# A recommender tower on one core: operand stack, squares and second layer reordered; squares of the first five blocks unsplit

### What does this kernel compute?

```python
e = stack([tbl_f[ids[:, f]] for f in range(39)], axis=1)        # (512, 39, 16)
x0 = h = e
for W in (W0, W1):                                              # (128, 39*39), (128, 39*128)
    h = einsum('bfd,bqd,hfq->bhd', x0, h, W.reshape(128, 39, -1))
    outs.append(h)
z = concatenate(outs, axis=1).sum(axis=2)                       # (512, 256)
h = maximum(concatenate([z, dense_ctx], axis=1) @ W_top1 + b_top1, 0)
h = maximum(h @ W_top2 + b_top2, 0)
y = h @ W_top3                                                  # (512, 1)
```

### Which lines change?

- VectorE makes the stack of block n+1 in step n, between the second half's products and their low parts; before, it made the stack of block n+2 at the end of step n.
- TensorE places the third operand of the next block at the end of a step, behind the squares, and the first two behind the first layer's low parts. The second layer's 13 matmuls of a step run in one piece at the end, where before they ran as 6, 2 and 5. The squares' matmul stays behind the rows; the MLP's second layer goes to the end and its last layer one step later.
- For blocks 0 to 4 the squares are multiplied in float32 with weights of their own, so that ScalarE's rounding and VectorE's split of them are left out.
- The waits for the second layer's and the MLP's weights move from the start to their first use. ScalarE makes the second part of block 2's rows before it copies the turned h1. The warming matmuls run in steps 1 to 3 instead of 1 to 4, on another wait and another bank.

```diff
@@ VectorE
             def split_squares(n):
-                dve.wait_ge(squares_ready, 2 * (n + 1))
+                if n < EXACT_BLOCKS:
+                    return
+                dve.wait_ge(squares_ready, 2 * (n + 1) - EXACT_BLOCKS)
...
                 multiply(n, k, 1, False)
                 if first:
                     take_rest(n + 1, k + 1, False)
-                if first:
                     take_third(n + 1, k + 1)
+                if more:
                     stack_parts(n + 1, k + 1, False)
                 take_lo(n, 1, False)
...
                 if more > 1:
                     take_third(n + 2, k + 2)
-                    stack_parts(n + 2, k + 2, False)
...
+            nc.vector.tensor_scalar(w0_squares[:], w0_ab_sb[:, TILES, :], masks_sb[:, PER_TILE + 2:PER_TILE + 3], None,
+                                    ALU.mult).then_inc(w0_step, 1)
@@ ScalarE
             def square(n, k, first):
-                if not first:
-                    act.wait_ge(squares_split, n)
+                if 0 < n <= EXACT_BLOCKS:
+                    act.wait_ge(h1_done, n)
+                elif n:
+                    act.wait_ge(squares_split, n - EXACT_BLOCKS)
...
             def square_hi(n, k, first):
-                if not first:
-                    act.wait_ge(h1_done, n)
+                if n < EXACT_BLOCKS:
+                    return
+                act.wait_ge(h1_done, n)
...
                 square(n, k, False)
-                take_h1t(n - 1)
                 if first:
                     take_second(n + 1, k + 1)
+                take_h1t(n - 1)
+                if c and k % CHUNK_BLOCKS == 1:
+                    keep_y(c - 1)
                 take_hi(n, 1, False)
...
                 keep_h1(n, False)
-                if mlp:
-                    keep_y(c)
...
-            act.wait_ge(top_loaded, 5 * DMAS_IN)
             for n in range(EARLY, BLOCKS):
+                if n == DENSE_STEP:
+                    act.wait_ge(top_loaded, 5 * DMAS_IN)
@@ TensorE
             def layer_squares(n):
-                pe.wait_ge(squares_split, n + 1)
-                nc.tensor.matmul(h1_ps[:], w0_hi[:, TILES, :], squares_hl[:],
-                                 start=False, stop=True).then_inc(h1_done, 1)
+                if n < EXACT_BLOCKS:
+                    pe.wait_ge(squares_ready, n + 1)
+                    nc.tensor.matmul(h1_ps[:], w0_squares[:], squares[:],
+                                     start=False, stop=True).then_inc(h1_done, 1)
+                else:
+                    pe.wait_ge(squares_split, n + 1 - EXACT_BLOCKS)
+                    nc.tensor.matmul(h1_ps[:], w0_hi[:, TILES, :], squares_hl[:],
+                                     start=False, stop=True).then_inc(h1_done, 1)
...
                 if fields[0] == 0:
+                    if c == 0:
+                        pe.wait_ge(w1_loaded, DMAS_IN)
...
                 if half == 0:
+                    if c == 0:
+                        pe.wait_ge(top_loaded, 5 * DMAS_IN)
...
-                def some_z2(i):
-                    if c is not None and phase:
-                        first = (phase - 1) * Z2_CUTS[-1]
-                        z2(c, range(first + Z2_CUTS[i], first + Z2_CUTS[i + 1]))
-
                 first = n == EARLY
                 if first:
                     layer_hi(n, 0, False)
-                else:
-                    place_outer(n, k, 1, False)
                 if mlp:
                     top1(c, 0)
-                some_z2(0)
                 turn(n - 1, n + 1)
-                if not last and not first:
-                    place_outer(n + 1, k + 1, 0, False)
+                if c and phase == 1:
+                    top3(c - 1)
                 if not first:
                     layer_hi(n, 0, False)
                 layer_lo(n, 0)
-                if first:
+                if not last:
                     place_outer(n + 1, k + 1, 0, False)
-                if not last:
                     place_middle(n + 1, k + 1, False)
...
-                        some_z2(1)
                     else:
                         if not last:
                             place_rows(n + 1, k + 1)
-                        if mlp:
-                            for m in range(M2):
-                                top2(c, m)
-                        some_z2(2)
 
                 sum_over_d(n - 1, k - 1, between)
                 layer_squares(n)
-                if n <= CHUNK_BLOCKS:
-
-                    pe.wait_ge(product_ready, 4 * (n + 1))
-                    keep_warm(5, outer_ps[:, 2, :])
+                if not last:
+                    place_outer(n + 1, k + 1, 1, False)
+                if n < CHUNK_BLOCKS:
+                    pe.wait_ge(sums_ready, SUMS * (n - 1) + 3)
+                    keep_warm(5, sums_ps[:, 0, :])
                 if mlp:
-                    top3(c)
+                    for m in range(M2):
+                        top2(c, m)
+                elif c is not None:
+                    z2(c, range((phase - 1) * FIELDS // 3, phase * FIELDS // 3))
...
-            pe.wait_ge(w0_step, 4)
+            pe.wait_ge(w0_step, 5)
...
-            pe.wait_ge(w1_loaded, DMAS_IN)
-            pe.wait_ge(top_loaded, 5 * DMAS_IN)
```

More of the change, by code:

```diff
@@ L59 @@
 TOP1_HALVES = (range(0, M1 // 2), range(M1 // 2, M1))
-Z2_CUTS = (0, 6, 8, FIELDS // 3)
 EARLY = 1
@@ L143, in dlrm_cin_tower @@
         products_lo = [sb(f"products_lo{i}", [P, PER_HALF, COLS], F32R) for i in range(2)]
+        w0_squares = sb("w0_squares", [P, H], F32)
         squares = sb("squares", [P, COLS], F32)
@@ L147, in dlrm_cin_tower @@
         h1t = sb("h1t", [P, GROUPS, H], F32)
-        masks_sb = sb("masks_sb", [P, PER_TILE + 2], F32)
+        masks_sb = sb("masks_sb", [P, PER_TILE + 3], F32)
         diag = [sb(f"diag{i}", [P, PER_TILE, GROUPS * SLOTS], F32) for i in range(2)]
@@ L1196 @@
     assert len(done) == PAIRS
-    masks = np.zeros((P, PER_TILE + 2), np.float32)
+    masks = np.zeros((P, PER_TILE + 3), np.float32)
     for r in range(P):
@@ L1203 @@
         masks[r, PER_TILE + 1] = -1.0 if kind == "weights_lo" else 0.0
+        masks[r, PER_TILE + 2] = 1.0 if kind == "hi" else 0.0
     id_data = np.stack([ids, size, last, first_row], axis=1)
```

### What did one profiled run look like?

The page is one execution under the profiler, slowest core; times in us unless marked ns, Lnnn a source line. Parts: engine busy times, 40 slices in busy tenths (PEclk is TensorE's granted clock), DMA queues, the critical chain, the costliest instruction groups (busy, mean ns, idle before and its releaser), DMA issues.

```text
span 236.1 us, 4153 instructions
## 1 busy us (share of the span) xinstructions
PE 206.6 (88%) x1488; PEld 152.7 (65%) x1488; DVE 173.3 (73%) x250; ACT 155.4 (66%) x327; POOL 139.9 (59%) x132
## 2 busy tenths in 40 slices
PE   0753894898988899999899899999998999999996
PEld 0231551555554577878677678787877787878995
DVE  4497996378989889898998778989878789731000
ACT  2514746486868778797887877878787868736103
POOL 3777778777777777777787777777776000000000
PEclk9975897699999999999999999999999999999999
DMA  4751695100000100010000010100000000000000
GB/s 121 155 202 14 177 386 154 11 11 13 4 10 7 12 8 9 6 16 6 9 8 10 6 12 6 12 7 10 7 8 7 0 0 3 0 0 4 0 3 0
DMA packets 9305, 8.47 MB, mean 36 GB/s; under 512 B 5507, under 2 KB 8195, under 8 KB 9156
## 3 DMA queue, kind: packets, MB, share of 16 engines
q1 hardware_dynamic: 4760, 6.64, 9.1%
q0 software_dynamic: 4096, 1.06, 4.9%
q10 hardware_dynamic: 428, 0.50, 0.8%
HBM read 7.85 MB, written 0.01 MB: 33 GB/s over the span
## 4 chain that ended last, share of the span: by engine, by line
PE 57%; DVE 5%; ACT 4%; issue 3%; DVEq 0%; ACTq 0%
PE top_ps L902 9%; PE sums_ps L877 7%; PE h_ps L845 7%; PE h_ps L852 6%; PE h_ps L846 6%; PE h_ps L1049 4%; PE outer_ps L829 3%; PE top_ps L928 2%; PE turn_ps L868 2%; PE top_ps L915 1%; PE top_ps L920 1%; ACT products_hi L550 1%; PE turn_ps L807 1%; DVE stack L415 1%; PE h_ps L840 1%
## 5 line engine op out<-in xcount | busy, mean ns | idle before, releaser
L324 POOL DMA_INDIRECT emb<-table,rows_sb x128 | 139.7, 1091 | 42.0 <-issue 38.7
L444 DVE TENSOR_TENSOR products_lo<-products,products_hi 128x1024 fp32r<-128x1024 f32 (+1 forms) x54 | 53.2, 1006 | 19.5 <-ACT products_hi L550 16.6
L550 ACT ACTIVATE products_hi<-products 128x1024 fp32r<-128x1024 f32 (+1 forms) x54 | 46.5, 880 | 14.7 <-issue 9.3
L845 PE MATMUL h_ps<-products_hi,w_hi 128*128 128x512 f32 x86 | 41.9, 487 | 0.0
L432 DVE TENSOR_TENSOR products<-outer_ps,kept 128x1024 f32<-128x1024 f32 x32 | 38.8, 1211 | 2.6 <-ACT kept L550 1.9
L550 ACT ACTIVATE sums<-sums_ps 128x320 f32<-128x320 f32 x61 | 26.6, 437 | 12.3 <-PE sums_ps L877 11.3
L846 PE MATMUL h_ps<-products_hi,w_lo 128*128 128x512 f32 x86 | 34.3, 399 | 0.0
L902 PE MATMUL top_ps<-sums,w_sb 128*128 128x128 f32 x234 | 31.4, 279 | 0.5 <-issue 0.5
L902 PEld LDWEIGHTS top_ps<-sums,w_sb 128*128 128x128 f32 x234 | 29.4, 192 | 2.4 <-issue 1.2
L852 PE MATMUL h_ps<-products_lo,w_hi 128*128 128x512 f32 x86 | 26.0, 405 | 0.0
L877 PE MATMUL sums_ps<-diag,h1t 64*128 64x160 f32 x248 | 25.2, 322 | 0.0
(11 more groups left out here) (109 smaller groups left out, 285.9 us busy)
## 6 DMA issues: line engine op xcount, KB each, us to landing
w_sb<-w SPq DMA_DIRECT2D x1, 2496.0 KB, 12.0
emb<-table,rows_sb POOLq DMA_INDIRECT x128
wtop_sb<-wtop SPq DMA_DIRECT2D x2, 512.0 KB
parts<-hot_sb SPq DMA_DIRECT2D x45, 7.0 KB, 1.8
hot_all<-rows_dram SPq DMA_DIRECT2D x1, 672.0 KB
sums<-hot_table ACTq DMA_DIRECT2D x1, 464.0 KB, 3.9
sums<-w_ab SPq DMA_DIRECT2D x1, 448.0 KB, 5.3
sums<-w_ba SPq DMA_DIRECT2D x1, 448.0 KB, 6.3
```

The lines of the kernel that those rows point to most:

```text
L324: nc.gpsimd.indirect_dma_start(emb[k][:, j, :], None, table, bass.IndirectOffsetOnAxis(ap=rows_sb[:, n, j:j + 1], axis=0),).then_inc(gathe ...
L444: nc.vector.tensor_tensor(products_lo[h][:, tiles, :], products[h][:, tiles, :], products_hi[h][:, tiles, :].bitcast(F32), ALU.subtract).t ...
L550: return nc.scalar.activation(out_, in_, ACT.Copy)
L845: nc.tensor.matmul(h1_ps[:], w0_hi[:, w, :], hi, start=(w == 0 and not exact), stop=False)
```

### How long did it take before?

| | |
|---|---|
| time before, median of 3 | 236.96 us (236.66 to 237.45) |
| the profiled execution's own time | 237.91 us |
| its span in the profile | 236.1 us |
| TensorE busy | 206.6 us (88%) |
| TensorE weight loads | 152.7 us (65%) |
| VectorE busy | 173.3 us (73%) |
| ScalarE busy | 155.4 us (66%) |
| GpSimd busy | 139.9 us (59%) |

### What did the forecast say?

It took the start, VectorE in blocks 1 to 4 and TensorE later as pacing, with the gather clipping about 7 us of early gain to 2; with 2.5 us from later blocks, 4.5 us saved: 232.5 us, range 229.5 to 235.8.

### Did it help?

Change in run time: +3.0%.

The changed kernel took 244.14 us (median of 4 runs, 242.4 to 246.0) against 237.09 us before: a ratio of 1.030, 95% interval 1.0214 to 1.0385. It is slower by 7.05 us. The profiled execution took 243.31 us, with a span of 241.5 us.

The account below looks back on a forecast made before the run.

Parts of the forecast that it names:

- VectorE saves 1.3 us a block in blocks 2 and 3: Blocks 2 and 3: VectorE loses its 0.75 us split of the squares and the stack fills a 0.63 us gap.
- some tenths: Early blocks: the float32 squares were to cost TensorE only some tenths of a us.
- Without its warming matmuls block 4 saves 1.25 us: Block 4: besides VectorE's saving, it loses the 1.25 us of warming matmuls as well.
- The start gives about 3 us: Start: TensorE's 3.48 us wait for the second layer's weights is dropped; about 3 us credited, as block 2 lands late.
- The gather clips the gain: Up to block 8: GpSimd's gather leaves a guessed 1.8 us of slack, so about 2 us of early gain survive.
- The second layer in one piece saves 0.3 us a block, 2.5 us together: Nine later blocks: with the outer products moved too, about two fewer changes between kinds of matmul a block.
- The gap of 0.28 us: Later blocks: shown as an example of the gaps at changes between kinds of matmul that the change removes.
- The other side: Eleven later blocks stall 0.5 us each from unfilled waits and the later stack: 240.5 us; slower was given 0.10.

### Why was the prediction wrong?

The forecast was 232.5 us, faster by 4.5; the kernel took 244.14 us, slower by 7.05. The main cause of that outcome is two moves in the order of work, which make TensorE wait for results that used to be ready. They are VectorE's stack, now made in the middle of the step, and the MLP's last two layers, now at the end of the step and in the next one. With both put back the kernel took 237.0 us, a ratio of 0.998 (0.9945 to 1.0014) to the kernel before, so the two hold the whole net loss, and what is left of the change nets to nothing that can be measured. With the stack alone put back it took 240.79 us (3.35 us less); with the MLP's order alone, 241.78 us (2.4 us less).

**VectorE saves 1.3 us a block in blocks 2 and 3, since the squares' split goes and the stack fills a gap: wrong, and the step that failed most.** VectorE did get less to do, and the gap did close. But the transposed stack is what TensorE places the next block from. Made behind the products, it put VectorE, TensorE and ScalarE into one chain: products, stack, placement, copy, products. TensorE stood 1.39, 1.25 and 0.72 us for it in blocks 2, 3 and 4, and once more, 1.20 us, at 116.30 us. The three blocks took 38.08 us, from one start of the squares' matmul on TensorE to another, where the kernel before took 35.95. With the stack back at the end of the step they took 35.60 us. There the split was still gone, and VectorE was busy 29.96 us in these blocks, not 32.69, but only 0.35 us came of it. TensorE's idle time fell to 2.84 us, from 4.52 in the kernel before (5.15 in the changed one), while its busy time rose to 32.76 us from 31.43: the float32 squares cost it 1.10 us a block for 0.48, "some tenths" in the forecast. So the time that VectorE saved did shorten TensorE's waits, and TensorE's added work took most of that back; no run has the float32 squares by themselves.

**Without its warming matmuls block 4 saves 1.25 us: mis-sized.** They had in part filled a wait. From block 4's squares to block 5's, the kernel with both put back took 10.00 us, without them; the kernel before with only its second layer in one piece took 10.38, with them. TensorE's wait for h1 there was 1.43 us without and 0.99 with them. Other parts of the change act in this stretch too, the float32 squares among them, so the 0.38 us is not theirs alone.

**The start gives about 3 us: right in mechanism, mis-sized.** The wait for the second layer's weights vanished and TensorE began 4.0 us earlier (35.56 for 39.54 us), but it then idled 3.56 us until block 2 had been gathered and stacked, and came back at half clock (granted 0.50); at the squares of block 1 only 1.1 us were left. Even these are not shown to be the change's: a stretch at half clock lies in the kernel before as well, ahead of block 2's placement. In the profiled execution of the kernel before with only its second layer in one piece, whose start is the old one, that stretch was shorter, and block 1's squares came at 48.84 us, where the changed kernel's came at 49.78.

**The gather clips the gain: the limit never acted.** There was no gain to clip; ScalarE took block 8's rows 8.6 us after the end of their last gather, where it had been 3.8.

**The second layer in one piece saves 0.3 us a block, 2.5 us together: mis-sized, and its cost left out.** In one piece its busy time is shorter, 27.6 us for 31.4. But blocks 10 and 11 gained only 0.27 us together. The gap of 0.28 us that the forecast took as a sample (150.54 us) is one between weight loads; TensorE's matmuls ran on through it, and in these two blocks of the kernel before they were busy 21.54 of 21.54 us. And the pieces had also filled waits. One of them (3.06 us) passed from blocks 5 to 7 to the tail, which is 3.1 us longer for it, but with this part of the change alone those blocks became only 1.6 us shorter, as TensorE stood idle there for 2.02 us and not 0.80. With this part alone the kernel before took 238.58 us, a ratio of 1.0061 (1.0031 to 1.0091): slower by 1.5 us.

**The MLP's order was not priced at all.** In the changed kernel its second layer comes last in the step, and ScalarE, working in order, copies it ahead of h1; TensorE stood 1.73 us for h1 in steps 9 and 13, where the kernel before waited 0.49 us for the MLP's copies (134.23 us) and not at all for h1, and the steps with the MLP (8 and 9, 12 and 13) took 25.94 and 25.96 us a pair for 24.49 and 24.40. ScalarE's order is only part of it: with just those copies moved behind the next squares, the wait for h1 fell to 0.56 us but the MLP's last layer then waited 0.86 us, and the pair still took 25.69 us. With the MLP's order put back, the pairs took 25.21 and 25.23 us, and with the stack put back too they returned to 24.57 and 24.49 us: the late stack has a share there as well. The Trainium skill (TensorE: Matmul & The Clock Gate, the table at its head) calls ScalarE's queue a strict first-in first-out one; the trace agrees, with h1 computed by about 135 us and copied at 138.04, behind the MLP's copies at 137.01.

**The other side was named with the right mechanism and the wrong weight.** The forecast put lost filling of waits and a late stack at 5.5 us lost and 240.5 us, as the unlikely case. The stalls came mostly in blocks 2 to 4, in 5 to 7 and beside the MLP, not evenly in each later block: blocks 10 and 11 were 0.27 us shorter than before.

One reading of the trace after misled as well. ScalarE stood 2.5 to 2.9 us for the second layer's end in steps 7, 11 and 15, and by its own squares step 7 grew by 2.4 us. With that copy alone moved behind the next squares the kernel took 243.17 us, not told apart from the 244.14: TensorE was at work on the second layer while ScalarE stood there. The Trainium skill (Perfetto Trace Analysis, Optimization Strategy) advises to look for gaps on the engine that one optimises for, within the stretch in question, and for what they wait on; here that is TensorE, whose two waits of 1.73 us and four for the stack (1.39, 1.25, 0.72 and 1.20 us) went away with the two moves put back.

What stays open: how much of the gain from each put-back is waiting time and how much the lower clock that sometimes follows a wait; why the two put-backs give 3.35 and 2.4 us one at a time and 7.1 us together; and what the start, the float32 squares and the warming matmuls are worth by themselves, as no run has one of them alone.

### What carries over to other kernels?

Before a piece of work is moved into a gap of its own engine, ask who consumes its result and when: a gap that closes on VectorE is no gain if TensorE then waits for what now comes later. Work that fills the bottleneck's waits for another engine can be worth its overhead, and the last thing in a step should be what nothing soon depends on, or have something behind it. Measure step lengths by marks on the bottleneck engine; a wait on an engine with slack can move its marks and cost nothing.

### What did the hardware show that was not expected?

A wait of 1.73 us in the middle of a dense stretch was at times followed by TensorE's lower clock. Four profiled kernels had the MLP's order and ScalarE's copies of it as changed: the changed kernel itself, and those with only the copy of the second layer moved, only the stack put back, and both. They hold eight such waits. Behind three of them, 1.2 to 1.6 us after TensorE had taken up work again, the granted clock fell from 1.00 to 0.50, and the matmuls took 0.63 us for 0.39. With the stack put back this happened in step 9 and not in step 13, and step 9 took 1.5 us longer (13.72 us against 12.20). So the same order of work can cost 1.5 us more or less from one place or execution to the next. In the four profiles whose waits at these places were under 0.9 us (the MLP's copies moved or its order put back, each with the stack late and with it put back) the clock stayed at 1.00 there.

The length of the wait alone does not decide it. In the same four profiles a wait for h1 of 1.64 to 1.70 us near 90 us had no fall behind it, nor had two in the kernel with the MLP's copies moved and the stack late, 2.66 us for the stack at 42.50 us and 1.78 us for h1 at 51.49 us. What does decide it, these runs do not show. The Trainium skill (TensorE: Matmul & The Clock Gate, "Wait — 56ns, not 53.3ns?") gives 426.7 and 215.7 ns from start to start of 512 columns at the two clocks, 1.2 and 2.4 GHz; the trace has 0.43 us, which agrees, and 0.23 us, a little more.
